# Turning attention context later, and the second norm's rows sooner, in a transformer block

### What does this kernel compute?

```python
x = x + attn(layernorm(x))   # rmsnorm'd latents -> q, k, v; rope; causal softmax; out @ w_o
h = layernorm(x)
gate = silu(h @ ((wq_gate - 128) * s_gate[:, None]).T)
up = h @ ((wq_up - 128) * s_up[:, None]).T
x = x + (gate * up) @ ((wq_down - 128) * s_down[:, None]).T
```

### What does the change do?

The context of a head's first query half is transposed at unit 19 of the head in place of unit 16. In the output projection, the rows of groups 1 to 6 are transposed after the second part of the next group in place of the fourth. ScalarE writes `h2` in two halves, and the first eight transposes wait for the first half alone. VectorE's two reading steps, `left_first` and `left_rest`, become one, `combine`; for groups 1 to 6 it stands between the next group's second and third additions. The cross sum of the second half's groups is taken from the transposed rows in PSUM in place of ScalarE's copy of them, and ScalarE's copy waits for it. For the last group `combine` stands behind the blend of M1.

```diff
-TURN_STEPS = (16, 30)
+TURN_STEPS = (19, 30)
...
     def turn(tt):
-        t.wait_ge(*s.act.at("ln2 h", tt))
+        t.wait_ge(*s.act.at("ln2 h left", tt))
...
         for c in range(16):
+            if c == 8:
+                t.wait_ge(*s.act.at("ln2 h", tt))
...
-        if n % 4 == 3 and n >= 7:
+        if n == 7 or n > 7 and n % 4 == 1:
             turn(n // 4 - 1)
...
+    def combine(tt):
...
+        upper, lower = m.ps_t2[:, 0:8, :], m.ps_t2[:, 8:16, :]
+        x11, x22, less = m.xc[M3][:, :, cols], m.xc[M4][:, :, cols], m.xc[M7][:, :, cols]
         v.wait_ge(*s.pe.at("h2 turned", tt, 0))
         if half == 0:
+            v.tensor_copy(x11, upper).then_inc(*dve.up("left read", tt))
+            v.wait_ge(*s.act.at("right", tt))
             v.wait_ge(*dve.at("left read", tt))
             v.tensor_add(m.xc[M5][:, :, cols], x11, less).then_inc(*dve.up("tok sum", tt))
             return
-        v.tensor_add(m.xc[M1][:, :, cols], x11, x22).then_inc(*dve.up("cross sum", tt))
-        v.tensor_add(m.xc[M2][:, :, cols], turned, x22).then_inc(*dve.up("left read", tt))
+        v.tensor_sub(m.xc[M6][:, :, cols], upper, x11).then_inc(*dve.up("left less", tt))
+        v.wait_ge(*s.pe.at("h2 turned", tt, 1))
+        v.tensor_add(m.xc[M1][:, :, cols], lower, x11).then_inc(*dve.up("cross sum", tt))
+        v.wait_ge(*s.act.at("right", tt))
+        v.tensor_add(m.xc[M2][:, :, cols], upper, x22).then_inc(*dve.up("left read", tt))
         v.tensor_sub(less, less, x22).then_inc(*dve.up("cross less", tt))
...
             v.bn_stats(st[:, ds * 6:(ds + 1) * 6], xp).then_inc(*dve.up("x1 stats", tt, ds))
+            if tt >= 2 and ds == 1:
+                combine(tt - 1)
...
-        if tt:
-            left_first(tt - 1)
...
-        if tt:
-            left_rest(tt - 1)
+        if tt == 1:
+            combine(0)
...
-    left_first(7)
     blend(0, M1)
-    left_rest(7)
+    combine(7)
...
     def right(tt):
         a.wait_ge(*s.pe.at("h2 turned", tt, 1))
+        if tt >= 4:
+            a.wait_ge(*s.dve.at("cross sum", tt))
...
+        if tt >= 2:
+            right(tt - 1)
         a.wait_ge(*s.dve.at("ln2 var", tt))
...
-        a.activation(m.h2[b][:, :], m.x1t[b][:, :], AF.Identity, bias=st[:, 28:29],
+        a.activation(m.h2[b][:, 0:1024], m.x1t[b][:, 0:1024], AF.Identity, bias=st[:, 28:29],
+                     scale=st[:, 27:28]).then_inc(*act.up("ln2 h left", tt))
+        a.activation(m.h2[b][:, 1024:2048], m.x1t[b][:, 1024:2048], AF.Identity, bias=st[:, 28:29],
                      scale=st[:, 27:28]).then_inc(*act.up("ln2 h", tt))
-        if tt:
-            right(tt - 1)
+        if tt == 1:
+            right(0)
```

More of the change, by code:

```diff
@@ L1489, in cast @@
         v.tensor_scalar(m.ring[j % RING][:, :], m.stg[n % STG][:, :], -128.0, None, ALU.add).then_inc(*dve.up("cast", n))
-    def left_first(tt):
+    def combine(tt):
         half, cols = tt // 4, slice(tt % 4 * 128, (tt % 4 + 1) * 128)
-        turned, x11 = m.ps_t2[:, 0:8, :], m.xc[M3][:, :, cols]
+        upper, lower = m.ps_t2[:, 0:8, :], m.ps_t2[:, 8:16, :]
+        x11, x22, less = m.xc[M3][:, :, cols], m.xc[M4][:, :, cols], m.xc[M7][:, :, cols]
         v.wait_ge(*s.pe.at("h2 turned", tt, 0))
         if half == 0:
[L1497 to L1507, removed]
+            v.tensor_copy(x11, upper).then_inc(*dve.up("left read", tt))
+            v.wait_ge(*s.act.at("right", tt))
             v.wait_ge(*dve.at("left read", tt))
```

### Where does the old version spend its time?

One profiled execution on the slowest core, in us unless ns is written; L12 is line 12 of the kernel. 1 busy time (PEld: TensorE's weight loads), 2 busy tenths in 40 slices (PEclk: granted clock), 3 DMA queues, 4 the chain that ended last, 5 costly groups with the idle time before them and its releaser, 6 DMA issues.

```text
span 1599.0 us, 27518 instructions; the slowest of 8 cores (1590.5 to 1599.0 us)
## 1 busy us (share of the span) xinstructions
PE 1498.4 (94%) x8591; PEld 753.3 (47%) x8756; DVE 881.1 (55%) x1612; ACT 637.2 (40%) x1008; POOL 176.7 (11%) x387
## 2 busy tenths in 40 slices
PE   3989999998999999998999999999999999999995
PEld 1545544455555555444444444444444444444442
DVE  6754447555555551556767667767767734242412
ACT  3744326555555553224554554464455400000000
POOL 0000003123333332000000000000000001020201
PEclk9999999999999999999999999999999999999998
DMA  9961051002121125544666656656656697767643
GB/s 223 223 133 53 1 89 31 15 14 41 28 42 28 28 34 127 185 165 143 167 177 175 176 170 177 180 164 181 183 159 177 175 275 201 241 178 231 181 131 79
DMA packets 54012, 215.14 MB, mean 135 GB/s; under 512 B 7408, under 2 KB 7408, under 8 KB 49136
## 3 DMA queue, kind: packets, MB, share of 16 engines
q1 hardware_dynamic: 42848, 164.34, 35.2%
q0 software_dynamic: 11024, 49.03, 15.2%
HBM read 219.34 MB, written 16.78 MB: 148 GB/s over the span
## 4 chain that ended last, share of the span: by engine, by line
PE 81%; DVE 8%; DMA 5%; issue 4%; ACT 1%; DVEq 0%; POOL 0%; SPq 0%; ACTq 0%; POOLq 0%
PE ps_m__58 L1397 4%; PE ps_m__59 L1397 4%; PE ps_m__56 L1397 4%; PE ps_m__54 L1397 4%; PE ps_m__57 L1397 4%; PE ps_m__55 L1397 4%; PE ps_m__60 L1397 4%; PE ps_m__61 L1397 4%; PE ps_f__45 L680 2%; PE ps_cx__41 L767 2%; PE ps_y__67 L1462 2%; PE ps_y__63 L1462 2%; PE ps_y__65 L1462 2%; PE ps_y__69 L1462 2%; DMA x<-x_oth 2%
## 5 line engine op out<-in xcount | busy, mean ns | idle before, releaser
L1489 DVE TENSOR_SCALAR ring<-stg 128x1024 bf16<-128x1024 int32 x88 | 59.9, 693 | 150.4 <-PE ps_y__65 L1462 74.1
L489 POOL TENSOR_TENSOR p<-p,mask__2 128x64 bf16<-128x64 bf16 (+1 forms) x256 | 96.2, 381 | 178.7 <-ACT p L1240 174.1
L1675 ACT ACTIVATE gate<-c,sgate_c__8 128x512 bf16<-128x512 f32 x88 | 63.3, 719 | 87.7 <-DVE c L1597 60.3
L1531 DVE TENSOR_TENSOR wc<-b,wc 128x1024 bf16<-128x1024 bf16 x132 | 90.5, 685 | 7.7 <-ACT b L1666 4.9
L1666 ACT ACTIVATE b<-stg 128x1024 bf16<-128x1024 int32 x88 | 92.0, 1045 | 0.9 <-DVE wc L1531 0.9
L1666 ACT ACTIVATE wc<-stg 128x1024 bf16<-128x1024 int32 x88 | 92.1, 1046 | 0.0
L767 PE MATMUL ps_cx__41<-v,p 128*128 128x129 bf16 x832 | 89.3, 220 | 0.5 <-POOL p L489 0.3
L767 PEld LDWEIGHTS ps_cx__41<-v,p 128*128 128x128 bf16 x832 | 64.2, 98 | 33.4 <-issue 2.5
L1240 ACT ACTIVATE p<-ps_s__42 128x512 bf16<-128x512 f32 (+3 forms) x128 | 61.7, 482 | 40.8 <-PE ps_s__42 L736 24.9
L1397 PE MATMUL ps_m__58<-xc,wc 128*128 128x512 bf16 x307 | 74.8, 385 | 2.4 <-DVE xc L1511 2.2
L1397 PE MATMUL ps_m__57<-xc,wc 128*128 128x512 bf16 x307 | 74.4, 379 | 0.7
(11 more groups left out here) (371 smaller groups left out, 3012.6 us busy)
## 6 DMA issues: line engine op xcount, KB each, us to landing
stg<-wg SPq DMA_DIRECT2D x88, 512.0 KB, 6.7
stg<-wu SPq DMA_DIRECT2D x88, 512.0 KB, 6.1
stg<-wd SPq DMA_DIRECT2D x88, 512.0 KB, 5.8
x<-x_oth SPq DMA_DIRECT2D x8, 1024.0 KB, 11.1
x<-x_own SPq DMA_DIRECT2D x8, 1024.0 KB, 10.4
wo_sb<-w_o POOLq DMA_DIRECT2D x16, 512.0 KB, 6.0
x1t<-x_own SPq DMA_DIRECT2D x8, 1024.0 KB, 6.4
x_scr<-x1t POOLq DMA_DIRECT2D x8, 1024.0 KB, 4.3
```

Source lines behind the costliest of these rows:

```text
L489: e.tensor_tensor(m.p[:, i % PRING, z0:a0 + 64], m.p[:, i % PRING, z0:a0 + 64], m.mask[:, 64 + z0 - a0:128], ALU.mult).then_inc(*pool.up(" ...
L1489: v.tensor_scalar(m.ring[j % RING][:, :], m.stg[n % STG][:, :], -128.0, None, ALU.add).then_inc(*dve.up("cast", n))
L1531: v.tensor_tensor(slot(m, i, r)[:, :], x[:, :], y[:, :], op).then_inc(*dve.up("mix", i, r))
L1675: a.activation(m.gate[:, b, ta * 512:(ta + 1) * 512], c[:, :], AF.Silu, scale=m.sgate_c[:, i + b:i + b + 1]).then_inc(*act.up("silu", i, w ...
```

### How fast was the old version?

| | us or share |
|---|---|
| median of 3 timed runs | 1597.93 us |
| profiled execution | 1600.57 us |
| span of the slowest core (cores: 1590.5 to 1599.0) | 1599.0 us |
| TensorE busy | 1498.4 us, 94% |
| VectorE busy | 881.1 us, 55% |
| ScalarE busy | 637.2 us, 40% |
| GpSimd busy | 176.7 us, 11% |
| granted TensorE clock, slowest core | 0.989 of full |

### What was expected?

TensorE was taken to bound both changed stages, so only its idle and low-clock time could be won: 1597.9 us less 22 (attention) and 3.5 (output projection) gives 1572.4 us, range 1564 to 1582.

### Did it help?

The kernel now needs 1.5% less time.

The changed kernel takes 1573.3 us (median of 4 runs, 1572.5 to 1574.1) against 1597.5 us. The ratio is 0.9849, 95% interval 0.9832 to 0.9866: 24.2 us, or 1.5%, less. These and all later times are medians of the executions in the fast state; with its one slow execution of four, at 1676.6 us, the kernel before has a median of 1597.7 us.

What follows compares the result with a forecast made beforehand.

Steps and rivals of the forecast that it cites:

- Three units are enough: Attention: a key projection plus three units' scores and values, estimated 2.1 us, about cover the longest wait of 2.0 us.
- nothing needs the turned context early: Attention: turning the context later delays nothing else; the next pass claims its bank eight units after the new place.
- The attention term: Attention: turning the first half's context later wins 21.0 us of waits and about 2 us more, together put at 22 us.
- the low clock: Attention: a key projection after a stall took 1.71 us, not 0.87; if some stalls end so, about 2 us returns.
- The projection term: Output projection: 3 us from the last turn and cross sum starting sooner, 0.5 us from group 0's halved norm; 3.5 us.
- The halved norm of group 0: Output projection, group 0: the halved norm saves 0.5 us.
- The way to end slower: Output projection: combine serialises VectorE and ScalarE, holding output banks 3 us in seven groups; attention's wait moves to key norms; about 1603 us.

### Why was the prediction right, and where two terms were off?

**The main cause.** The change is worth 24.2 us because the context of a head's first half is turned at unit 19 in place of 16. With that move alone, and nothing of the output projection changed, the kernel took 1574.7 us; with everything but that move it took 1598.0 us; the kernel before took 1598.7 us beside both. VectorE had been busy with the bound of the next head, about 3.3 us, when the pass ended, and TensorE waited for the normalised rows in 14 heads, 21.0 us in all. With the bound moved from unit 8 to unit 3 of a head that wait fell to 2.8 us, which shows that the bound was its cause.

**Three units are enough.** It was forecast that three units' scores and values with a key projection, some 2.1 us, just cover the longest wait of 2.0 us. They do, and more amply: in the changed kernel these three units take 2.5 to 2.9 us from score to score in the heads with a key projection, the rows are ready at least 0.6 us before TensorE turns them, and no wait for them is left. It was also forecast that nothing needs the turned context early; right, no new wait appeared in attention.

**The attention term was 22 us and measured 24.3 us.** Beside 21.0 us of waits the forecast had about 2 us for the low clock, and the sum rounded down to 22. On each core a stretch at half clock came with just one stall of the 14, the longest. It is worth 1.6 us: in the kernel with the projection part alone, two cores had the same 14 waits and no such stretch, and attention took 285.6 us on them in place of 287.2 us. The piece left out is the lost overlap: the recorded wait begins at the end of the matmul before it, where a running stream would have started the next one 0.16 us earlier, 14 x 0.16 = 2.2 us by this estimate. The pieces add up to 24.8 us, 0.5 us more than was measured; where that half microsecond went is not shown.

**The projection term was 3.5 us and measured about 0.5 us by the spans of the stages.** This step failed in size. Its mechanism came about: the last turn waits 0.3 us in place of 3.0 us, and M1 starts 8.7 us after the last projection part in place of 11.0 us, 2.2 us sooner. Three things were missed.

- The turn of group 6 used to fill the time between the last projection part and the last residual addition, for which M5 waits. M5 starts 1.2 us after the last part in both kernels, so the 0.9 us of that turn, now done earlier, only make the last part later. The halved norm of group 0, put at 0.5 us, gave nothing: TensorE's wait at that turn fell from 1.7 to 1.4 us, but the second turn now waits 0.3 us. Together the first part of the stage became 1.2 us longer.
- The cross sum waits less for ScalarE's read, but the blend ahead of it waits for a cast that ScalarE does only after both halves of the last norm. With that cast ahead of the norm, M1 started 1.45 us sooner (7.26 us in place of 8.71 us after the last part). The forecast named the blend and did not price it.
- Behind the cross sum stands ScalarE's chain: its last read of turned rows, casts, a copy of M5, a table load of 1.28 us, an activation and the copy of M2, which VectorE needs before M1's bank is free for the first M7. M7 starts 10.0 us after M1 on all eight cores of the changed kernel, and 10.0 us again when M1 was made sooner; before it was 9.5 us, and M7 waited for nothing. Seven of the eight cores are at half clock for a shorter time behind M1 (on one core the granted clock was 0.66 from 748 to 756 us before, and 0.76 from 715 to 722 us and 1.00 after that in the changed kernel), and M1 and M2 together take 5.0 us in place of 6.1 us. But M7 then waits 1.2 to 1.6 us on these cores. On the eighth core M1 and M2 take 6.3 us, M7 waits for nothing, and it starts no later. So nothing comes of the faster products: the end of this stretch is set by ScalarE, not by TensorE. The Trainium skill, "ScalarE: Activation LUTs", section "What ACT_TABLE_LOAD costs", gives about 1283 ns for the load, and the trace agrees at 1.28 us.

So of the 2.2 us by which M1 came sooner, 1.2 us were lost ahead of M5 and 0.5 us behind M1.

The two misses, 2.3 us too little in attention and 3 us too much in the projection, nearly cancel. That the sum of 1572.4 us lay within 1 us of 1573.3 us is luck; that attention makes nearly the whole gain is not.

**The way to end slower** that the forecast named, output banks held up by VectorE's combined reads, did not happen: in the changed kernel TensorE waits for no residual addition within the projection, only for the last one ahead of M5. Its price of 1603 us does not follow from its terms either: 21 us more, with attention's 22 us still won, would be 1597 us, and with nothing won 1619 us.

### What carries over to other kernels?

When one engine waits for another's result at a fixed place of a steady pattern, look at what the late engine did just before: if it was busy with work for later, asking a few steps later is the cheap cure, provided nothing needs the result soon. Moving the other engine's work is riskier, since a block of it moved out of one deadline's way can land in front of another: here the same 3.3 us of work, five units earlier, cost 30 us where the later turn won 24 us. And before pricing a wait at a stage's end, follow the next engine's queue past it; what follows may be set by a chain that is almost as long.

### What was not expected of the hardware?

- A short stall costs more than its recorded length: the wait is counted from the end of the matmul before it, and the 0.16 us by which a running stream would have overlapped the two come on top, by estimate 2.2 us in 14 stalls.
- In the kernel before, 13 of the 14 stalls per core (1.6 us at most) left the granted clock at full, and at the one of 2.0 us it fell to half on all eight cores, worth 1.6 us. With the projection part alone the same stall of 2.0 us did so on six cores of eight. With the bound moved, stretches at half clock came with only some of the 14 stalls of 1.9 to 2.5 us, and the mean over attention was 0.94 on the slowest core. The length of a stall alone, by these runs, does not tell which clock follows.
- VectorE does its instructions strictly in program order, and the run with the bound moved shows what that means: a copy needed a turn that TensorE had begun at 458.51, 0.38 us of work, and started only at 462.53, when the bound was done. The Trainium skill, "PSUM — Partial Sum Buffer", section "Engine vs sequencer instructions", states this of the queues of VectorE, ScalarE and GpSimd, and the trace agrees.
